# A graph kernel on one core: the pair products of the second half signal once for two pairs

## The edit

Pair 0 of the first iteration and the very last pair add 1 to the count of finished pairs when they end. Of the others only the even pairs add to it, and they add 2: the count reaches its value for an odd pair p together with that for pair p+1. No wait, no order and no other instruction is changed.

```diff
-            def pair(p, j, made):
+            def pair(p, j, made, signal=0):
                 pe.wait_ge(s_oha if BY_ACT[j] else s_oh, made)
                 pe.wait_ge(s_pa, p + 6 - P_BACK[j % (2 * PPC)])
                 for t in range(UT):
                     last = mm(pair_ps[j % (2 * PPC)], ld[:, j % LR, t, :], poh[:, j % PR, t * P:(t + 1) * P],
                               start=(t == 0), stop=(t == UT - 1))
-                last.then_inc(s_pp, 1)
+                if signal:
+                    last.then_inc(s_pp, signal)
 
             window(0, 0, 1)
-            pair(0, 0, 1)
+            pair(0, 0, 1, 1)
             with pe.Fori(0, NL) as i:
                 for j in range(2 * PPC):
-                    pair(2 * PPC * i + j + 1, j + 1, BY_ACT[0:2 * PPC].count(BY_ACT[j + 1]) * i + MADE[j + 1])
+                    pair(2 * PPC * i + j + 1, j + 1, BY_ACT[0:2 * PPC].count(BY_ACT[j + 1]) * i + MADE[j + 1],
+                         2 if j % 2 else 0)
                     if j == PPC - 1:
                         window(2 * i + 1, 1, i + 1)
                 window(2 * i + 2, 0, i + 2)
-            pair(2 * PPC * NL + 1, 1, BY_ACT[0:2 * PPC].count(BY_ACT[1]) * NL + MADE[1])
+            pair(2 * PPC * NL + 1, 1, BY_ACT[0:2 * PPC].count(BY_ACT[1]) * NL + MADE[1], 1)
```

## The computation

```python
# layer 0: message sums by destination
msgs = edge_weight[:, None] * h[src]
x = x + segment_sum(msgs, dst, 12500)
# layer 1: attribute sums by source, then a small network over the nodes
sums = segment_sum(edge_attr_64, src, 12500)
counts = segment_sum(ones(400000), src, 12500)
v_e = sums / maximum(counts, 1)[:, None]
comb = concat([relu(layernorm(x)), v_e, global_attr[0]])
# three layers of matmul, relu and batch norm, added to x
```

## Where the time went without the edit

| what | value |
|---|---|
| time, median of 3 runs | 5573.04 us (5567.24 to 5575.16) |
| profiled execution, its time and span | 5571.96 us, 5570.1 us |
| TensorE busy | 4751.7 us, 85% |
| VectorE busy | 4285.3 us, 77% |
| GpSimd busy | 4064.3 us, 73% |
| pair products (line 1471) busy | 908.7 us, 7808 matmuls |
| adds of pairs (line 1189) | 488, 277 ns each |
| ends of the adds (line 1190), first and last start | 4119.8 and 5308.9 us |

### Profiler output for the unedited kernel

One profiled execution on the slowest core, in us unless ns is written; L12 is line 12 of the kernel. 1 busy time (PEld: TensorE's weight loads), 2 busy tenths in 40 slices (PEclk: granted clock), 3 DMA queues, 4 the chain that ended last, 5 costly groups with the idle time before them and its releaser, 6 DMA issues.

```text
span 5570.1 us, 149046 instructions
## 1 busy us (share of the span) xinstructions
PE 4751.7 (85%) x47433; PEld 3774.2 (68%) x47433; DVE 4285.3 (77%) x15178; ACT 2901.5 (52%) x6985; POOL 4064.3 (73%) x4177
## 2 busy tenths in 40 slices
PE   3389999999999999999999999999748888888855
PEld 2267776677676677776777676677538888888833
DVE  7798888888888888888888888888736666666633
ACT  0155555555545545555545555545436666766705
POOL 4777777777777777777777777777777777777760
PEclk7699999999999999999999999999979999999967
DMA  4322222222222222222222222222135555555541
GB/s 94 79 60 59 52 53 56 56 53 57 55 52 57 56 53 53 58 53 52 59 53 53 59 53 53 59 52 53 39 92 135 132 139 135 132 141 134 134 86 23
DMA packets 700924, 407.53 MB, mean 73 GB/s; under 512 B 550800, under 2 KB 569943, under 8 KB 699943
## 3 DMA queue, kind: packets, MB, share of 16 engines
q1 hardware_dynamic: 567065, 260.64, 19.5%
q0 software_dynamic: 133184, 138.25, 9.9%
HBM read 287.94 MB, written 110.61 MB: 72 GB/s over the span
## 4 chain that ended last, share of the span: by engine, by line
PE 58%; DVE 14%; issue 10%; POOL 8%; DVEq 7%; ACT 1%; SPq 1%; DMA 1%; POOLq 0%
PE PS L1425 27%; PE PS L1439 17%; POOL sorted_d L584 8%; PE PS L1471 6%; DVE S L1149 3%; DVEq L1186 2%; PE PS L1463 2%; PE PS L1350 2%; DVE Xr L880 2%; PE PS L1348 2%; DVEq L1190 2%; DVE PS L874 1%; DVE wlo L1110 1%; DVEq L778 1%; DVE Hs L1181 1%
## 5 line engine op out<-in xcount | busy, mean ns | idle before, releaser
L584 POOL DMA_INDIRECT sorted_d<-S,sidx x3125 | 3076.0, 984 | 1009.9 <-issue 947.6
L670 ACT COPY VT<-PS 128x343 f32<-128x343 f32 x4176 | 1854.6, 476 | 383.9 <-PE PS L1425 368.8
L1425 PE MATMUL PS<-khot,wlo 128*128 128x343 bf16 x12528 | 1916.9, 310 | 41.7 <-DVE wlo L1110 41.7
L1425 PEld LDWEIGHTS PS<-khot,wlo 128*128 128x128 bf16 x12528 | 1203.3, 98 | 681.0 <-DVE wlo L1110 49.8
L1439 PE MATMUL PS<-VT,Hs 128*64 128x126 f32 x22736 | 1309.3, 278 | 206.0 <-issue 153.0
L1439 PEld LDWEIGHTS PS<-VT,Hs 128*64 128x64 f32 x22736 | 1266.8, 141 | 256.8 <-issue 169.2
L1110 DVE SCALAR_TENSOR_TENSOR wlo<-iota_b,acol,PS 128x384 bf16<-128x384 bf16 x2088 | 1256.6, 602 | 0.0
L593 POOL DMA_INDIRECT S<-h_tab,gsrc_i x1037 | 983.6, 949 | 351.8 <-issue 310.6
L1109 DVE TENSOR_SCALAR khot<-iota_k,acol 128x686 bf16<-128x686 f16 x2088 | 894.8, 429 | 421.9 <-PE PS L1425 408.5
L1471 PE MATMUL PS<-Hs,S 128*65 128x128 f32 x7808 | 908.7, 277 | 155.1 <-DVE Hs L1181 100.0
L1471 PEld LDWEIGHTS PS<-Hs,S 128*65 128x65 f32 x7808 | 866.2, 140 | 190.1 <-issue 128.5
(11 more groups left out here) (281 smaller groups left out, 2177.7 us busy)
## 6 DMA issues: line engine op xcount, KB each, us to landing
S<-sorted_d SPq DMA_DIRECT2D x495, 260.0 KB
S<-in_edge_attr SPq DMA_DIRECT2D x125, 800.0 KB
sorted_d<-S,sidx POOLq DMA_INDIRECT x3125
S<-h_tab,gsrc_i POOLq DMA_INDIRECT x1037
h_tab<-Hs SPq DMA_DIRECT2D x7, 448.0 KB
Hs<-rec_d SPq DMA_DIRECT2D x2, 1568.0 KB, 15.9
out<-VT SPq DMA_DIRECT2D x6, 448.0 KB, 6.0
src_c<-in_src SPq DMA_DIRECT2D x125, 12.5 KB
```

The source lines that it names most:

```text
L584: pool.indirect_dma_start(out=sorted_d, out_offset=bass.IndirectOffsetOnAxis(ap=sidx[:, q, t:t + 1], axis=0), in_=es[:, q, t, :], in_offse ...
L670: nc.scalar.copy(A_out[:, h * (B // 2):(h + 1) * (B // 2), k * SPAN:(k + 1) * SPAN], A_ps[2 * k + h].rearrange("p (h d) -> p h d", d=SPAN) ...
L1425: last = mm(A_ps[a], wlo[:, k % 3, n, :], khot[:, k % 3, h * KH:(h + 1) * KH], start=(n == 0), stop=(n == 2))
```

## A guess before measuring

VectorE's chain of instructions was taken as the bound of an iteration, 44.0 us. Holds of 0.9 and 1.7 to 3.2 us, about 2.9 likeliest, over 27 iterations add 78 us: 5650 us, range 5605 to 5695.

## Measured

Slower: a run takes 1.8% more time than it did.

The changed kernel takes 5672.35 us (median of 8 runs, 5668.44 to 5677.88) against 5573.46 us before (8 runs): ratio 1.0179, 95% interval 1.0167 to 1.019, that is 98.9 us slower. The profiled execution has a span of 5669.6 us, 99.5 us more. All of it lies in the loop of the second half: from the first add of a pair to the last there are 1189.2 us before (4119.72 to 5308.89) and 1292.5 us after (4115.46 to 5407.93), 44.0 and 47.8 us for an iteration.

A forecast was written before the change was run, and what follows sets the result against it.

The forecast's parts named there:

- the hold at add 1: First half of the second loop's iteration: add 1 waits for pair 2 and comes 0.9 us later.
- The hold at add 9: Second half of the iteration: add 9 waits for the window and pair 10, costing 1.7 to 3.2 us.
- undisturbed pair 9: Case at add 9: pair 9 and the window take 1.96 and 2.11 us, leaving a wait of 1.7 us.
- a slow pair 9: Case at add 9: pair 9 and the window take 5.6 us, so add 9 comes 3.2 us later.
- The other odd adds: Odd adds of the iteration except 1 and 9: they find their even pair done, no cost.
- The bound: Loop of the second half: VectorE's chain of instructions sets an iteration, 44.0 us.
- The strongest way to no change: TensorE sets the iteration, three one-hots' lead covers held-back adds: 5573 us; within 0.2% 11%, faster by over 0.2% 4%.

## Afterwards

### Why the prediction was right, and where its steps missed

The prediction was 5650 us in a range of 5605 to 5695, and slower with 85%; 5672.35 us was measured.

**Main cause, right.** In the loop TensorE makes 18 "pairs" (products of 16 matmuls) in an iteration, with a longer product, a "window", behind pair 9 and behind pair 18; VectorE builds a one-hot matrix for each of ten of them (ScalarE for the rest) and adds each finished pair to the sums. A step is the time from the start of the add before to the start of the named one. In some iterations TensorE's granted clock fell to 0.50 for 3.4 us near a window, called half clock here, and in the others it stayed at full clock. The prediction said that the add of an odd pair now waits for the even pair behind it, that this is not free just behind the two windows, and that VectorE can do nothing else meanwhile. The cause of the 99 us is this: the adds near the windows, where VectorE had caught up with TensorE, are held for the next pair, and all of VectorE's work behind them comes later. When only eight of the eighteen pairs of an iteration, 1, 2, 9 to 12, 17 and 18, signalled one by one again and the ten others still two by two, the kernel took 0.9998 of the time before (0.9989 to 1.0008). With pairs 9 and 10 alone sharing a signal it took 45 us more. VectorE's one-hots come later, and TensorE waits for them: its idle time ahead of pair products that ends with a one-hot went from 100.0 to 181.9 us, all of the growth ahead of pairs 6, 8, 15 and 17. The adds 11 and 17 cost as well, as told below. The wait for a PSUM bank to come free did not grow: pair 18 stood still for 2.04 us until the end of add 15 before and after, 55.1 and 55.2 us in all. ScalarE waited 104 us longer for adds, but no idle time of another engine ends with its one-hots.

**The sizes, wrong in two directions.** The prediction put 0.9 us on the hold at add 1 and about 2.0 us on that at add 9, 2.9 us an iteration; the loop grew by 3.8. Over all iterations the steps to adds 9 and 10 grew by 1.37 us together, less than the lowest 1.7 us of the prediction, and the steps to adds 17 and 1 by 2.27 us. That the total came within 21 us of the measured 99 is in part luck, as one term was too large and the other too small.

**The hold at add 1, too small.** The prediction read 0.9 us from one iteration. In the same trace pair 2 ended 0.95 to 1.61 us after the start of add 1 in the 25 iterations, 1.18 in the median, and the iteration that was read has 0.96, nearly the least; a held add starts some 0.14 us after that. At full clock the step to add 1 grew by 1.32 us. In 20 of 25 iterations the clock was at half in this stretch, and the stretch lasted 1.8 us longer still.

**The hold at add 9, right at full clock, too large on average.** The prediction had 1.7 us with an undisturbed pair 9 and 3.2 with a slow one, and took the mixture. At full clock the stretch grew by 1.89 us. With a slow pair 9 it grew by 1.99 us, not 3.2: in such iterations add 10 had been waiting for pair 10 before the change too, and that wait went away. On average less was lost than either, 1.37 us, as half clock came in 8 of 25 iterations at this window and not in 16.

**The other odd adds, two missed.** The prediction said that they find their even pair done. Add 17 does so at full clock only; its step grew by 0.48 us on average. Add 11 did not in the trace before the change, where pair 12 ended 1.06 us after the start of add 11 (median). It does so in the changed kernel only thanks to the hold at 9: with the pairs 1, 2, 9, 10, 17 and 18 signalling one by one again 20 us of the loss stayed, and the step to add 11 was 1.09 us longer.

**TensorE's clock, taken as unchanged.** The prediction had a slow pair 9 in its mixture, but no term for a clock that the change itself moves. Half-clock stretches, each after some 2 us of idle time on TensorE, went from 22 to 28 in 50 windows, fewer at pair 9 (16 to 8) and more at pair 18 (6 to 20). At pair 18's window they now cost 1.80 us instead of 1.21: with half clock add 17 waits 0.69 us longer for the slow pair 18 and add 1 another 0.92 us for pair 2, where before the steps to these adds grew by 0.09 and 1.10. That is 19 of the 99 us, most of what the prediction was short of. The Trainium skill (TensorE: Matmul & The Clock Gate, section HAM oscillation — how this bites in real kernels) tells of a kernel whose waits between bursts bring the clock down again and again. The trace agrees in part: the clock went to 0.50 behind 28 of the 50 gaps, and the 22 others passed at full clock. What makes one gap cost the clock and the next not is not settled here, nor why the change moved the half-clock stretches from one window to the other.

**The bound, too simple.** The prediction took VectorE's chain as what sets the iteration. With 1.48 us of additions whose results nothing reads put on VectorE behind add 9, and all signals one by one, the kernel lost only 5 us: the stretch grew by 1.18 us in iterations at full clock and not at all in those at half clock, where TensorE's pair 9, window and pair 10 decide. Part of the small loss is that half clock came less often at this window, 9 times in 25 and not 16. The hold costs about 2 us at either clock, as one-hot 13 and add 10, a step of 1.97 us, now start behind the end of pair 10, where the one-hot had run beside the window and pair 10 before. The strongest way to no change was that TensorE sets the pace and the lead of three one-hots covers the holds; it did not come about, as TensorE's gaps ahead of pairs 6, 8, 15 and 17 show: there the lead was used up.

### What to carry to other kernels

A signal for two results is a wait on the later one, and an in-order engine pays for it in all the work that stands behind the wait. Look for the places where the consumer has caught up with the producer, above all where something else (here a window of 2.1 us) stands between the two results; at the other places sharing the signal is free, and here it also brought nothing. To price a hold, ask which work was running beside the awaited result and will now run behind it: the hold is paid less the waits behind it that it makes unnecessary, here none at full clock and 1.53 us at half. Read its length in many iterations and not in one.

### What was not expected of the hardware

- TensorE's granted clock fell to 0.50 for some 3.4 us within 1.4 us of resuming after 1.92 to 2.06 us of idle time, in 22 (before), 28 (after) and 42 (after, with VectorE's work moved) of 50 such places. The same gaps also passed at full clock.
- On VectorE the register load of an add (0.30 and 0.19 us) is hidden when a 1.23 us one-hot stands ahead of it, and laid bare when it does not: steps of 1.97 and 1.20 us, so that the one-hot with its preparation adds only 0.77 us.
